# Inverting two head groups' softmax denominators inside the attention loops, and finishing the last group by samples

### What is the reference?

```python
# layer 0 (attn): logits = q.k * scale[h], own key masked by -inf
# layer 1 (ffn):  logits = gamma * zscore(q.k * hd**-0.5)
attn = softmax(logits, axis=-1)
out = einsum('bhij,bjhd->bihd', attn, v).reshape(b, n, c)
h = h + (out @ w_proj + b_proj)
# layer 1 goes on: layernorm, top-2 of 4 experts (192 -> 768 -> 192), layernorm
```

### Which lines change?

Group 0's sum moves into pair 3 and goes to bank 1, the bank of the mixes, and its inversion and product into pair 4; group 1's mix now waits until the logarithm has read that bank. Group 1's sum moves into pair 5, its inversion comes before ScalarE's last copy of a turned tile. Group 2 is mixed, copied, summed, inverted, multiplied and projected one sample at a time, the second sample's values in a bank of their own, and the first projections of group 0 come ahead of the last mix.

```diff
--- before.py
+++ after.py
@@ -101,7 +101,7 @@
 TEXT_V_BANKS, IMAGE_V_BANKS = (0, 5), (1, 6)
 PV_BANK = 1
 GRAM_BANKS = (1, 7, 0)
-SUM_BANKS = (5, 6, 4)
+SUM_BANKS, LAST_SUM_BANKS = (1, 5), (4, 6)
 Y_BANKS = ((6, 7), (2, 3))
 H_BANKS = (4, 5, 1)
 COMB_BANK = 0
@@ -298,8 +298,8 @@
             sem(n) for n in "xt_psum xt_ready qt_psum qt_ready kt_psum kt_ready vt_psum".split())
         l_psum, mx_ready, p_ready, t_psum, act_turned, dve_turned = (
             sem(n) for n in "l_psum mx_ready p_ready t_psum act_turned dve_turned".split())
-        pv_psum, o_ready, den_psum, inv_ready, on_ready, pr_psum, res_ready, resb_ready = (
-            sem(n) for n in "pv_psum o_ready den_psum inv_ready on_ready pr_psum res_ready resb_ready".split())
+        pv_psum, o_ready, den_psum, den_read, inv_ready, on_ready, pr_psum, res_ready, resb_ready = (
+            sem(n) for n in "pv_psum o_ready den_psum den_read inv_ready on_ready pr_psum res_ready resb_ready".split())
         mean_psum, image_psum, xc_ready, factor_ready, scaled_ready = (
             sem(n) for n in "mean_psum image_psum xc_ready factor_ready scaled_ready".split())
 
@@ -812,8 +812,12 @@
                 if after < PAIRS:
                     pe_image_logits(pe, s, after, 0)
                     pe_fill(pe, s, TILES * pair, FILL_STEP[s][1])
+                if pair == 3:
+                    pe_sums(pe, s, 0)
                 if pair in (2, 4):
                     pe_mix(pe, s, pair // 2 - 1, 0)
+                if pair == PAIRS - 1:
+                    pe_sums(pe, s, 1)
                 pe_turn_probs(pe, s, TILES * pair)
                 if after < PAIRS:
                     pe_image_logits(pe, s, after, 1)
@@ -822,53 +826,77 @@
                     pe_fill(pe, s, TILES * pair + 2, FILL_STEP[s][2])
                 if pair in (2, 4):
                     pe_mix(pe, s, pair // 2 - 1, 1)
-            for g in range(GROUPS - 1):
-                pe_sums(pe, s, g)
             pe_turn_probs(pe, s, NL - 1)
+
+        def part_count(s, g, b=0):
+
+            return (GROUPS + 1) * s + g + b + 1
 
         def pe_mix(pe, s, g, b):
 
             pe_wait_turned(pe, s, GL * g + GL - 1)
             pe_wait_turned(pe, s, GL * g + GL - 2)
             pe.wait_ge(v_ready, 2 * s + 2)
-            if g:
-
-                pe.wait_ge(o_ready, GROUPS * s + g)
+            if g == 1:
+
+                pe.wait_ge(den_read, part_count(s, 0))
+            elif g:
+
+                pe.wait_ge(o_ready, part_count(s, 1))
             for whole in (True, False):
                 for j in range(GH):
                     pair = GH // 2 * g + j // 2
                     c = (2 if j % 2 else 0) if whole else 1
                     rows_ = slice(0, 128) if whole else slice(64, 128) if j % 2 else slice(0, 64)
-                    ins = nc.tensor.matmul(PS[HW * j:HW * j + HW, PV_BANK, T * b:T * b + T], va[rows_, b, c, pair, :],
-                                           turned[rows_, pair, c, PSTART_AT[b]:PSTART_AT[b] + T], start=(b == 0 and whole), stop=not whole,
-                                           skip_group_check=True)
-            if b == BC - 1:
+                    ins = nc.tensor.matmul(PS[HW * j:HW * j + HW, mix_bank(s, g, b), T * b:T * b + T], va[rows_, b, c, pair, :],
+                                           turned[rows_, pair, c, PSTART_AT[b]:PSTART_AT[b] + T],
+                                           start=(whole and (b == 0 or g == GROUPS - 1)), stop=not whole, skip_group_check=True)
+            if b == BC - 1 or g == GROUPS - 1:
                 ins.then_inc(pv_psum, 1)
 
+        def mix_bank(s, g, b):
+
+            return T_BANKS[s][0] if g == GROUPS - 1 and b else PV_BANK
+
+        def last_tokens(b):
+
+            return slice(T * b, T * b + T)
+
         def pe_sums(pe, s, g):
 
-            pe.wait_ge(o_ready, GROUPS * s + g + 1)
+            pe.wait_ge(o_ready, part_count(s, g))
+            if g == 1:
+                pe.wait_ge(p_ready, NL * s + cell_count(PAIRS - 2, TEXT_SECOND))
             nc.tensor.matmul(PS[:, SUM_BANKS[g], 0:T2], spread, osb[:, g, :], start=True, stop=True).then_inc(den_psum, 1)
 
+        def pe_last_sums(pe, s, b):
+
+            pe.wait_ge(o_ready, part_count(s, GROUPS - 1, b))
+            nc.tensor.matmul(PS[:, LAST_SUM_BANKS[b], last_tokens(b)], spread, osb[:, GROUPS - 1, last_tokens(b)], start=True,
+                             stop=True).then_inc(den_psum, 1)
+
         def pe_out(pe, s):
 
-            def project(g, first=0, end=4):
-                pe.wait_ge(on_ready, GROUPS * s + g + 1)
-                for i, r, o, n in tuple(token_blocks())[first:end]:
+            def project(g, blocks_, b=0):
+                pe.wait_ge(on_ready, part_count(s, g, b))
+                for k in blocks_:
+                    i, r, o, n = tuple(token_blocks())[k]
                     ins = nc.tensor.matmul(token_psum(RES_BANKS, i, r, n), rden[:, g, o:o + n], w_out[:, s, g, :],
                                            start=(g == 0 and i != 1), stop=(g == 2), skip_group_check=True)
                 return ins
 
             pe.wait_ge(ld_out, 16)
-            for b in range(BC):
-                pe_mix(pe, s, 2, b)
-
-            project(0, 0, 1)
-            pe_sums(pe, s, 2)
-            project(0, 1)
-            project(1)
-            project(2, 0, 2).then_inc(pr_psum, 1)
-            project(2, 2).then_inc(pr_psum, 1)
+            project(0, (0, 1))
+            pe_mix(pe, s, 2, 0)
+            pe_mix(pe, s, 2, 1)
+            project(0, (2, 3))
+            pe_last_sums(pe, s, 0)
+            project(1, (0,))
+            pe_last_sums(pe, s, 1)
+            project(1, (1, 2, 3))
+            project(2, (0,), 0)
+            project(2, (1,), 1).then_inc(pr_psum, 1)
+            project(2, (2, 3), 1).then_inc(pr_psum, 1)
             pe_keep_clock(0, AFTER_LAYER[s])
 
         def pe_keep_clock(bank, n):
@@ -1142,17 +1170,25 @@
                 act_exp(act, s, pair, TEXT_FIRST)
                 if pair:
                     take_turned(act, nc.scalar.copy, s, TILES * pair - 1, act_turned)
+                if pair == 4:
+                    act_inverse(act, ch, s, 0)
                 act_exp(act, s, pair, TEXT_SECOND)
                 act_exp(act, s, pair, IMAGE_CELL)
                 if s and pair == 0:
                     act_factor(act, ch, 2)
+            act_inverse(act, ch, s, 1)
             take_turned(act, nc.scalar.copy, s, NL - 1, act_turned)
-
-            for g in range(GROUPS):
-                act.wait_ge(den_psum, GROUPS * s + g + 1)
-                o = rden[:, g, :]
-                ch.link(nc.scalar.activation(o, PS[:, SUM_BANKS[g], 0:T2], ACT.Ln))
-                nc.scalar.activation(o, o, ACT.Exp, scale=-1.0).then_inc(inv_ready, 1)
+            for b in range(BC):
+                act_inverse(act, ch, s, GROUPS - 1, b)
+
+        def act_inverse(act, ch, s, g, b=0):
+
+            act.wait_ge(den_psum, part_count(s, g, b))
+            bank, at = (LAST_SUM_BANKS[b], last_tokens(b)) if g == GROUPS - 1 else (SUM_BANKS[g], slice(0, T2))
+            o = rden[:, g, at]
+            nc.scalar.activation(o, PS[:, bank, at], ACT.Ln).then_inc(den_read, 1)
+            act.wait_ge(den_read, part_count(s, g, b))
+            nc.scalar.activation(o, o, ACT.Exp, scale=-1.0).then_inc(inv_ready, 1)
 
         def act_experts(act):
             for h in range(2):
@@ -1328,8 +1364,13 @@
 
         def dve_attention(dve, ch, s):
             def values_summed(g):
-                dve.wait_ge(pv_psum, GROUPS * s + g + 1)
+                dve.wait_ge(pv_psum, part_count(s, g))
                 nc.vector.tensor_copy(osb[:, g, :], PS[:, PV_BANK, 0:T2]).then_inc(o_ready, 1)
+
+            def last_values_summed(b):
+                dve.wait_ge(pv_psum, part_count(s, GROUPS - 1, b))
+                at = last_tokens(b)
+                nc.vector.tensor_copy(osb[:, GROUPS - 1, at], PS[:, mix_bank(s, GROUPS - 1, b), at]).then_inc(o_ready, 1)
 
             def turned_of(u):
                 if not turned_by_act(u):
@@ -1374,16 +1415,20 @@
                 turned_of(TILES * pair + 1)
                 if s and pair == 0:
                     dve_scaled_queries(dve, 2)
+                if pair == 4:
+                    dve_divide(dve, s, 0)
             turned_of(NL - 1)
-            for g in range(GROUPS - 1):
-                dve_divide(dve, s, g)
-            values_summed(GROUPS - 1)
-            dve_divide(dve, s, GROUPS - 1)
-
-        def dve_divide(dve, s, g):
-            dve.wait_ge(inv_ready, GROUPS * s + g + 1)
-            o = rden[:, g, :]
-            nc.vector.tensor_tensor(o, o, osb[:, g, :], ALU.mult).then_inc(on_ready, 1)
+            dve_divide(dve, s, 1)
+            for b in range(BC):
+                last_values_summed(b)
+            for b in range(BC):
+                dve_divide(dve, s, GROUPS - 1, b)
+
+        def dve_divide(dve, s, g, b=0):
+            dve.wait_ge(inv_ready, part_count(s, g, b))
```

(3 more changed lines are left out.)

### Where does the old version spend its time?

The page is one execution under the profiler, slowest core; times in us unless marked ns, Lnnn a source line. Parts: engine busy times, 40 slices in busy tenths (PEclk is TensorE's granted clock), DMA queues, the critical chain, the costliest instruction groups (busy, mean ns, idle before and its releaser), DMA issues.

```text
span 214.1 us, 3840 instructions; the slowest of 8 cores (209.7 to 214.1 us)
## 1 busy us (share of the span) xinstructions
PE 192.8 (90%) x1447; PEld 140.7 (66%) x1447; DVE 103.1 (48%) x262; ACT 93.4 (44%) x239; POOL 69.9 (33%) x135
## 2 busy tenths in 40 slices
PE   0399999999999988999899999988999999999980
PEld 0399998947564544576577555444559998889970
DVE  0219754441565634341223775544475634256764
ACT  2133232445544554123145954644137674666601
POOL 4099800078898281009999000000220000000000
PEclk9999999999999999999999999999999999999995
DMA  5999991000000404600000000000000000000001
GB/s 123 279 245 249 228 396 42 0 2 5 0 0 3 147 3 165 279 0 0 0 3 0 0 2 3 2 3 0 0 3 0 0 0 3 0 0 0 0 3 53
DMA packets 3100, 11.99 MB, mean 56 GB/s; under 512 B 451, under 2 KB 1418, under 8 KB 2826
## 3 DMA queue, kind: packets, MB, share of 16 engines
q1 hardware_dynamic: 2496, 11.39, 17.6%
q10 hardware_dynamic: 586, 0.35, 0.7%
HBM read 11.47 MB, written 0.27 MB: 55 GB/s over the span
## 4 chain that ended last, share of the span: by engine, by line
PE 84%; ACT 5%; DVE 4%; DMA 3%; issue 2%; SPq 0%; ACTq 0%; DVEq 0%
PE PS L941 10%; PE PS L918 10%; PE PS L792 7%; PE PS L877 6%; PE PS L715 5%; PE PS L733 4%; PE PS L413 4%; DMA haar<-in_haar 3%; PE PS L842 3%; PE PS L858 3%; PE PS L383 3%; PE PS L484 2%; PE PS L372 2%; ACT probs L1122 2%; PE PS L500 2%
## 5 line engine op out<-in xcount | busy, mean ns | idle before, releaser
L1122 ACT ACTIVATE probs<-PS,mx 128x178 f32<-128x178 f32 x72 | 23.0, 424 | 0.1
L1403 DVE TENSOR_TENSOR hid_lo<-hid,hid_hi 128x370 fp32r<-128x370 f32 x24 | 13.1, 546 | 20.1 <-ACT hid L1171 16.5
L877 PE MATMUL PS<-mask_txt,ident_bf 128*128 128x512 bf16 x81 | 22.5, 381 | 0.0
L1289 DVE TENSOR_REDUCE mx<-PS 128x2 f32<-128x356 f32 x36 | 17.9, 524 | 9.1 <-PE PS L746 7.6
L1131 DVE COPY turned<-PS 128x384 f32<-128x384 f32 x24 | 13.2, 555 | 16.8 <-PE PS L792 16.8
L1168 ACT ACTIVATE hid_hi<-PS,late 128x370 fp32r<-128x370 f32 x24 | 13.6, 569 | 17.4 <-PE PS L941 17.3
L792 PE MATMUL PS<-early,probs 128*128 128x128 f32 (+1 forms) x108 | 18.0, 279 | 3.0 <-ACT probs L1122 3.0
L918 PE MATMUL PS<-hid_hi,w_parts 128*128 128x370 f32 x72 | 20.3, 336 | 0.0
L792 PEld LDWEIGHTS PS<-early,probs 128*128 128x128 f32 (+1 forms) x108 | 11.6, 141 | 9.3 <-issue 6.0
L1131 ACT COPY turned<-PS 128x342 f32<-128x342 f32 x12 | 5.3, 444 | 25.9 <-PE PS L792 25.9
L918 PE MATMUL PS<-hid_lo,w_parts 128*128 128x370 f32 (+1 forms) x48 | 15.9, 331 | 0.0
(11 more groups left out here) (246 smaller groups left out, 413.9 us busy)
## 6 DMA issues: line engine op xcount, KB each, us to landing
w<-in_w SPq DMA_DIRECT2D x1, 2304.0 KB, 8.6
w<-in_w SPq DMA_DIRECT2D x1, 1536.0 KB, 22.2
w<-in_w_rest SPq DMA_DIRECT2D x2, 768.0 KB, 13.9
w_qk<-in_w_qk SPq DMA_DIRECT2D x2, 576.0 KB, 16.1
rows<-in_rows SPq DMA_DIRECT2D x1, 768.0 KB, 17.4
w_pw<-in_w_pw SPq DMA_DIRECT2D x1, 720.0 KB, 15.5
pl_cols<-in_pl_cols SPq DMA_DIRECT2D x1, 576.0 KB, 8.8
pg_cols<-in_pg_cols SPq DMA_DIRECT2D x1, 576.0 KB, 11.0
```

The lines of the kernel that those rows point to most:

```text
L877: nc.tensor.matmul(PS[:, bank, 0:4 * NTXT], ident_bf[:], mask_txt[:].unsqueeze(1).to_broadcast([128, 4, NTXT]), start=True, stop=True)
L1122: ins = nc.scalar.activation(probs[:, (TILES * pair + tile) % PRING, j, 0:T], by_two(bank_of(s, pair, cell))[:, i, :], ACT.Exp, bias=cell_ ...
L1289: nc.vector.tensor_reduce(cell_pair(mx, pair, cell), by_two(bank_of(s, pair, cell)), AX.X, ALU.max, negate=True).then_inc(mx_ready, 1)
```

### How fast was the old version?

| | before |
|---|---|
| time, median of 3 runs | 216.28 us |
| the profiled execution's own time | 215.87 us |
| its span, slowest core (core 4) | 214.1 us |
| spans of the cores | 209.7 to 214.1 us |
| granted TensorE clock, cores | 0.990 to 0.997 |
| busy PE / DVE / ACT / POOL | 192.8 / 103.1 / 93.4 / 69.9 us |
| share of PE in the chain that ended last | 84% |

### Did it help?

Faster: a run takes 1.2% less time than it did.

The changed kernel takes 213.17 us (median of 4 runs, 212.65 to 213.84) against 216.14 us: a ratio of 0.9882, 95% interval 0.9854 to 0.9910. It is about 3.0 us faster.

The account below looks back on a forecast made before the run. Each attention layer's end was taken as bound by a chain through TensorE: 2.1 us gained, 0.65 lost in the loops, net 1.4 a layer, 2.8 in all; 216.28 - 2.8 = 213.5 us, range 212.2 to 215.2.

Parts of the forecast that it names:

- The tail: End of each attention layer, from denominator sums to projection end: 7.0 us instead of 9.1, 2.1 us gained a layer.
- a wait of 0.58 us: Layer end: TensorE waits 0.58 us for the last mix while ScalarE runs both logarithm/exponential pairs after the last copy.
- The wait before the last turn: Layer end: the last turn waits until its bank is copied out, 0.4 us added to the remaining TensorE work.
- The loops: Pairs of the inner loop taking the moved sums and inversions: 0.65 us lost a layer.
- group 0's sum: Pair 3: 0.60 us of work meets an idle 0.25 us, so 0.35 us lost.
- The inversion in pair 4: Pair 4: ScalarE takes about 1.0 us more ahead of exponentials; the next turn waits about 0.3 us for probabilities.
- the mix: Pair 4, group 1: needs only the logarithm, ready near 75.0 us, where it began anyway; ends at 75.95 us.
- Group 1's sum: Lies in the idle 1.02 us before 79.93 us, so free.
- The way to a slower time: Pair 4's inversion displaces over 2 us a layer; with 0.6 us net loss each, 217.5 us; chance of slower 0.04.

Follow-up runs that it names:

- the loops alone: Against the changed kernel, group 2 handled whole again, inversions of groups 0 and 1 and group 0's early projections kept; 215.32 us, ratio 0.9962.
- the samples alone: Against the changed kernel, sums, inversions and products of groups 0 and 1 back behind the loop, only group 2 by samples; 214.27 us, ratio 0.9955.

### Why was the prediction right?

The prediction was 213.5 us, in a range of 212.2 to 215.2; the kernel took 213.17 us, and 213.40 us when it ran again. The time and the way of the gain came as forecast, but one term was too large and the clock was left out.

**Main cause.** At the end of each attention layer a chain through all three engines became a chain of TensorE's own work. Between two points that all kernels share (for layer 0 from the unused matmuls in its first pair of heads to those behind its projection, for layer 1 from there to those behind its own), layer 0 fell from 34.29 to 32.73 us, and layer 1 from 63.66 to 62.10 us where the clock was whole: 1.56 us each, 3.1 together. With the inversions of groups 0 and 1 in the loops, but the last group whole, the gain was 0.84 us a layer; with only the last group's work by samples it was 0.54; together they gain 1.56, 0.18 more than the sum. Why more is not shown; it may be that each part hides behind projection work that the other leaves free.

**The tail (forecast: 2.1 us gained a layer).** Measured from the start of the text turns of the last pair to the end of the projection it went from 9.91 us (79.93 to 89.84) to 7.89 us (80.13 to 88.02): 2.02. The way of the sum was right: the first two sums left the tail, 0.60 us each; a wait of 0.58 us for ScalarE's last copy of turned probabilities was filled with 0.66 us of group 0's projection (it stood with the copy, and not behind it beside the inversions, as the prediction has it); and the wait of 0.40 us for the copy of the last group's values vanished. With the last group left whole, TensorE stood 0.18 us for that copy and 0.53 us for the product; by samples, both went behind group 1's projection. The wait before the last turn, which the forecast put at 0.4 us, was 0.37.

**The loops (forecast: 0.65 us lost a layer).** This term of the sum was too large: it was 0.45. From the unused matmuls in the first pair to the text turns of the last one it took 24.38 us before (55.55 to 79.93) and 24.83 after (55.30 to 80.13). The forecast let group 0's sum delay the turn behind it by 0.35 us; it was 0.18. From the unused matmul in front of it to the turn were 0.64 us before (70.56 to 71.20) and 0.82 after (70.31 to 71.13), so of 0.60 us of work 0.42 fitted in. The forecast counted only the 0.25 us that stand as idle before the turn, but in these rows the unused matmul is given 0.39 us and the sum behind it starts after 0.22: the end shown lies later than the point where the next may start, so starts have to be compared with starts. The inversion in pair 4 cost 0.32 us (1.20 from unused matmul to turn before, 1.52 after) for a forecast of 0.3, and the mix began 0.15 us after the logarithm's end and did not wait for the exponential, as forecast. Group 1's sum was free, as forecast (1.40 us from the unused matmul in front of it to the turns, before and after), but by little: it waited 0.32 us for VectorE's copy, which the product of group 0 had pushed back, and the turns began at once behind it.

**What was left out: the clock.** The forecast let the gain of both layers pass whole to the end (net 1.4 us a layer, 2.8 in all). The layers gained more, 1.56 each, but in layer 1's front the granted clock fell from 2.4 to 1.2 GHz on some cores. The kernel before did not show this in its profile: all 8 cores had whole clock there. In 29 of its runs beside the experiments none of 232 core spans had a mean clock of 0.985 or less. But in two more, of 217.09 and 217.34 us, 6 of 16 core spans had 0.975 to 0.983: it can lose the clock too, at a place that is not on record. In the changed kernel the clock fell at the end of a gap of 0.74 us, in which TensorE waits for copied queries, and stayed down for about 3.4 us; the layer then took 63.66 us instead of 62.10, all that it had gained. In seven of its eight runs there were such cores (22 of 64 by a mean clock of 0.985 or less), and in six the slowest core was one: these runs took 213.4 us on average, the two others 212.65 and 212.60, so in the kernel's time the loss is about 0.8 us. On the chip where both kernels ran together the gain was 2.3 us (215.69 to 213.40) and not 2.8.

So 213.5 came out also because two errors met, and that is luck: a layer's gain was put at 1.4 us and measured at 1.56, twice, and a loss in the slowest core was not foreseen. With two unused matmuls moved into the gap no core lost the clock and the kernel took 211.88 us, 1.5 us less than the changed kernel beside it. The same move in the kernel before shortened layer 1 by 0.43 us and its time by nothing that is clear of the noise (215.22 against 215.62 us), so about 1.1 of the 1.5 us is clock.

That this move keeps the clock up in the changed kernel is shown: none of 32 core spans was low with it, 22 of 64 without. Why the same gap did no harm before the change can be read from the profiles. The clock records of each core begin with its rise to 2.4 GHz, 9.0 to 15.4 us into the span. Counted from that rise, the gap ended after 88.32 to 88.95 us on all 11 profiled cores that lost the clock: 8 in two runs of the changed kernel, 3 with one part of the change alone. On the 29 others that had the gap of 0.74 us it ended after at most 88.26 us or at least 88.98, in the kernel before after 89.75 to 91.13. Counted from the start of the kernel there is no such order: 99.8 to 104.0 us on the cores that lost the clock, 99.1 to 104.8 on the others. The change brought the gap 1.6 us forward, and so into that stretch on some cores; with the gap filled to 0.31 us three cores lay in it too, at 88.55 to 88.67 us, and kept their clock. This is a sorting of cores, and no run shifted the gap in time alone.

The Trainium skill (TensorE: Matmul & The Clock Gate, What's actually happening) says that the monitor which gates the clock runs freely and does not start anew with the kernel. The traces agree: the time since the core's own clock rose sorts the 40 cores with the gap, and the time since the kernel's start does not.

**The way to a slower time** that the forecast named, that the inversion in pair 4 pushes more than 2 us of work back a layer, did not come: it was 0.32 us.

### What carries over to other kernels?

At the end of a software-pipelined loop, list what the bound engine must still do and what it merely waits for; work of finished groups moved into the loop, a split of the last group, and independent projections put in front of waits each took away one wait here, and the gains somewhat more than added up. Read what a loop has room for from start to start of the bound engine's instructions, not from the idle time shown. Where a time has to be split in parts of half a microsecond, compare stretches between the same two instructions core by core: by the whole time the loops alone (215.32 us) looked worse than the samples alone (214.27 us), though each layer was 0.3 us shorter, because more of their core spans had lost the clock (18 of 80 against 6 of 80). And where a change moves work in time, look for old gaps of the bound engine behind it: here one that had cost only its own 0.74 us cost the clock once it came 1.6 us earlier.

### What did the runs show of the hardware?

A gap of 0.74 us in work that was otherwise dense stood before a fall of TensorE's granted clock to half for about 3.4 us, at a cost of 1.56 us on the core, on 5, then 3 of 8 cores that execute the same instructions; with the gap cut to 0.31 us none fell. Which cores lost it went with the time from the rise of the core's own clock to the end of the gap: 88.32 to 88.95 us on the 11 that did, less or more on the 29 that did not. All eight cores kept a granted clock of 1.00 over most of the span with TensorE busy for about 90% of it; the mean clocks of the cores were 0.990 to 0.997 before the change and 0.984 to 0.997 after it.
